# A transformer block on eight cores: the first stream's transpose from its own product, Squares on ScalarE, and the dummies around the query product

## The chip, the cores and the metric

The kernel runs on all eight cores of one Trainium2 chip. Each core computes one batch element, and the cores do not exchange anything. The metric is the device time of the slowest core, in microseconds (us). A core has five engines that this kernel uses side by side: TensorE (PE; the load of its stationary operand is shown as PEld), VectorE (DVE), ScalarE (ACT), GpSimd (POOL) and the DMA queues, most of them issued by SyncE (SP). The engines wait for each other by semaphores.

## The reference

One batch element x has 128 tokens of 128 features; its context has 120 rows of 128 features. Four layers are added to x one after another:

```python
x = x + xattn0(ctx, ctx, layernorm(x))     # 16 heads of 8; output @ Wo.T + bo
x = x + moe(layernorm(x))                  # 2 shared experts, 16 routed, top 4, exact gelu
x = x + xattn1(layernorm(x), ctx, mask)    # one head, masked softmax, + bo
x = x + selfattn(layernorm(x))             # q, k, v each from a tree of 16 leaf MLPs
```

For each of q, k and v of the last layer a token walks down a tree of depth 4 (the sign of a node's score decides) to one of 16 leaves, and the leaf's MLP (128 to 64, ReLU, to 128) gives the result. The layer norm subtracts the mean and divides by the root of the mean square plus 1e-5.

## The kernel before

Everything is one tile of 128 tokens, so there are no loops over tiles. Each engine has its own instruction list, written out by hand, and the order in the lists with the semaphores between them is the schedule. All loads are issued at the start, in order of use. A product of f32 operands is two passes of TensorE.

`warm(count, width)` issues dummy products of zeros on TensorE, 512 columns wide unless said otherwise.

*Opening.* The stream x is centred (`x0b`), transposed (`X0T_P`, copied to `x0T` by ScalarE), and its rstd is spread by a second transpose (`RB0`, copied to `rb0`). The query product `QT0_P` (L547) takes `wqk` and `x0T`; VectorE multiplies it by `rb0` into `qT0`. The scores of four groups of heads (L553) and their transposed twins (L558) follow. Dummies stand between these products.

*Attention to the first stream.* VectorE takes maxima, TensorE subtracts them (`less_max`), ScalarE takes the exponentials (`probT`), TensorE sums them (`denominators`) and weights the values (`values`). VectorE forms `rden` and `onT`. `WOC_P` and `CVO_P` are the output weights multiplied by a centring matrix (identity minus 1/128), with one more column that gives the row mean; VectorE and ScalarE copy them to `woc` and `cvoc`. So the product `Y0` (L629) is already centred, and its last column is the mean.

*First stage (experts).* VectorE adds `Y0` and `x0b` into `xc[1]`. From there two branches go: `mean_square` on VectorE, then the power -1/2 on POOL (`rstd`, `rstd_of`, L223), spread by the transpose RB1; and the transpose of `xc[1]` (L634), copied by ScalarE (`xcT[1]`, shown as x1cT), which gives the router's logits (`LOG`, L638). `normalize` multiplies both into `xnT[1]` (x1nT). In between stand products for the second stage: `CTXW` (L626) gives `kT1` and `vT1` on ScalarE, `kT1` gives `CTXP` (L631, L635), and ScalarE copies that to `aK` and `cB`. ScalarE then takes `lexp` (the exponential of the logits), loads the table for gelu (L330) and takes five gelus; the up products are L651, the gated ones go to the down products L666.

*Second stage.* `xc[2]` and its transpose, masked scores, exponential, `p1T`; `vo` (context values times output weights), its sum and `vom` on POOL; the stream is kept multiplied by the softmax's sum (`diag`). `ZT` and `Z` are the third stream, transposed and plain.

*Third stage.* ScalarE copies `ZT` to `xcT[3]` (x3cT). TensorE begins the first eight up products of the trees with the stream not yet normalised (`ffn_up_raw`, L700) while VectorE copies `Z` to `xc[3]` and squares it, POOL takes rstd, and RB3 (L708) spreads it. With `xnT[3]` come the node scores (L711) and the other up products (L718). ScalarE adds the bias and applies ReLU (`bias_relu`, L356), 24 times. VectorE and POOL mask the result into `hid`; `ffn_down` (L733) adds up q, k and v. Chunks come in groups of four, two groups for each of the three nets; `s_net` counts finished nets.

*End.* `qT` (ScalarE), `kT` (VectorE), their scores (L759), the maximum, the exponential, its transpose (L763), `p2T`, `v` (VectorE), the last product (L767) and the output.

The order of TensorE's list between the attention and the experts before the change, in the code:

```python
pe.matmul(Y0[:, 0:DM], pc[:, C_BO0:C_BO0 + 1].broadcast_to([D, T]), center[:, :], start=True, stop=False)
pe.wait_ge(s_woc, 1)
pe.matmul(CVO_P[:, :], pv[:, V_WV:V_WV + 128], woc[:, :], start=True, stop=True).then_inc(s_cvop, 1)
for i, w in ((0, C_AK), (1, C_AV)):
    pe.matmul(CTXW[:, i * 128:i * 128 + S2], pc[:, w:w + 128], ctxT_sb[:, 0:S2], start=True, stop=True).then_inc(s_cp, 1)
```

## Time and profile before

| | |
|---|---|
| median of three runs | 44.14 us (44.06 to 44.19) |
| profiled execution | 44.09 us |
| its span, slowest core (3) | 42.1 us; all cores 41.4 to 42.1 |
| TensorE busy | 36.9 us, 88% of the span, 327 instructions |
| TensorE weight loads | 28.3 us, 67% |
| VectorE busy | 21.0 us, 50%, 63 instructions |
| ScalarE busy | 20.9 us, 50%, 63 instructions |
| GpSimd busy | 14.8 us, 35%, 43 instructions |
| table loads of ScalarE | 3 (L303 at 1.22, L330 at 16.20, L337 at 19.34), 1.28 us each |
| loads | 5.22 MB from HBM, the last one over near 20.5 us |

The span runs from the first to the last instruction of the slowest core; the 2 us beside it are outside every engine's work. Busy shares are averages over stages with different limits. TensorE's share holds dummies, and matmuls are pipelined, so that a row's duration is longer than the distance to the next. L12 means line 12 of the kernel. In a row, `out<-in` names tiles without their numbers, and `[0.9 <-PE bank L638]` says how long the engine was idle and what ended it.

### The profile page before, as it was taken

What the parts mean: (1) busy time and instruction counts of PE and PEld (TensorE: products, weight loads), DVE (VectorE), ACT (ScalarE), POOL (GpSimd) and SP (SyncE); (2) the same over time, 40 slices, a digit from 0 to 9 for tenths busy, and PEclk for the clock granted to TensorE, in tenths of its full rate; (3) what the DMA queues carried; (4) which work ended last, traced back from release to release, by engine and by line L of the source; (5) the groups of instructions that cost most, each with busy time, mean ns of one, the idle gap of its engine ahead of it and who ended that gap; (6) DMA issues with size and microseconds to landing.
All of it is one profiled execution on the core that took longest, in us unless ns stands there. A gap on an engine that the chain in (4) does not pass through costs nothing.

```text
span 42.0 us, 910 instructions; the slowest of 8 cores (41.4 to 42.1 us)
## 1 busy us (share of the span) xinstructions
PE 36.9 (88%) x327; PEld 28.3 (67%) x327; DVE 21.0 (50%) x63; ACT 20.9 (50%) x63; POOL 14.8 (35%) x43
## 2 busy tenths in 40 slices
PE   0999999989999987999999699999999999798400
PEld 0326444876987676999653289877999999695200
DVE  0007210899874539279725666276916517622310
ACT  0849520069505358999751520004999999042000
POOL 4995456000096198844350002700280190000000
PEclk9999999999999999999999999999999999999999
DMA  0131996999899899999860000000000000000002
GB/s 0 35 100 13 209 105 206 307 240 267 208 324 382 246 308 363 339 374 363 327 257 12 0 0 16 8 0 0 8 0 0 0 0 0 0 0 0 0 3 59
DMA packets 1504, 5.34 MB, mean 127 GB/s; under 512 B 175, under 2 KB 860, under 8 KB 1244
## 3 DMA queue, kind: packets, MB, share of 16 engines
q1 hardware_dynamic: 1356, 5.21, 41.9%
q10 hardware_dynamic: 144, 0.08, 0.7%
q8 instruction: 2, 0.03, 0.4%
q14 instruction: 2, 0.02, 0.1%
HBM read 5.22 MB, written 0.07 MB: 126 GB/s over the span
## 4 chain that ended last, share of the span: by engine, by line
PE 60%; ACT 17%; DVE 13%; issue 3%; DVEq 0%
ACT biased L356 16%; PE bank L528 10%; PE bank L651 5%; PE bank L666 5%; PE bank L572 5%; PE bank L700 5%; DVE negmax L389 4%; PE bank L733 3%; PE bank L553 3%; PE bank L718 3%; PE bank L565 2%; DVE hid L509 2%; PE bank L536 1%; PE bank L690 1%; PE bank L767 1%
## 5 line engine op out<-in xcount | busy, mean ns | idle before, releaser
L528 PE MATMUL bank<-zero 128*128 128x512 f16 (+1 forms) x18 | 7.0, 492 | 1.0 <-DVE zero L393 1.0
L356 ACT ACTIVATE biased<-bank,pc 128x128 f32<-128x128 f32 x16 | 4.3, 391 | 3.9 <-PE bank L718 3.9
L718 PE MATMUL bank<-x3nT,w_sb 128*128 128x128 f32 x32 | 4.3, 283 | 0.0
L509 DVE TENSOR_TENSOR hid<-biased,taken 128x512 f32<-128x512 f32 x4 | 2.8, 699 | 3.0 <-ACT biased L356 3.0
L297 POOL TENSOR_TENSOR hid<-biased,taken 128x512 f32<-128x512 f32 x2 | 2.3, 1159 | 5.3 <-ACT biased L356 5.3
L718 PEld LDWEIGHTS bank<-x3nT,w_sb 128*128 128x128 f32 x32 | 3.8, 191 | 0.3 <-issue 0.2
L223 POOL TENSOR_TENSOR rstd<-ve,minushalf 128x1 f32<-128x1 f32 x3 | 1.7, 568 | 6.4 <-DVE ve L377 6.4
L314 ACT ACTIVATE probT<-bank 120x512 f32<-120x512 f32 x4 | 2.3, 597 | 3.4 <-PE bank L565 3.3
L528 PEld LDWEIGHTS bank<-zero 128*128 128x128 f16 x18 | 2.2, 129 | 2.4 <-issue 1.1
L733 PE MATMUL bank<-hid,w_sb 128*128 128x128 f32 x32 | 3.8, 276 | 0.0
L733 PEld LDWEIGHTS bank<-hid,w_sb 128*128 128x128 f32 x32 | 3.7, 192 | 0.0
L389 DVE TENSOR_REDUCE negmax<-bank 128x4 bf16<-128x480 f32 x4 | 2.4, 650 | 1.2 <-PE bank L553 1.2
L651 PE MATMUL bank<-x1nT,up_sb 128*128 128x128 f32 x18 | 2.4, 279 | 0.2 <-DVE x1nT L385 0.2
L356 ACT ACTIVATE biased<-scaled,pc 128x128 f32<-128x128 f32 x8 | 2.4, 404 | 0.0
L651 PEld LDWEIGHTS bank<-x1nT,up_sb 128*128 128x128 f32 x18 | 2.2, 191 | 0.4 <-issue 0.4
L267 POOL TENSOR_TENSOR downc<-down_sb,downc 128x768 f32<-128x768 f32 (+1 forms) x2 | 2.3, 1156 | 0.1
L733 PE MATMUL bank<-w_sb,hid 128*128 128x128 f32 x16 | 2.3, 276 | 0.0
L700 PE MATMUL bank<-x3cT,w_sb 128*128 128x128 f32 x16 | 2.2, 281 | 0.0
L700 PEld LDWEIGHTS bank<-x3cT,w_sb 128*128 128x128 f32 x16 | 2.0, 194 | 0.1
L666 PE MATMUL bank<-downc,gated 128*128 128x129 f32 x16 | 2.0, 280 | 0.0
L733 PEld LDWEIGHTS bank<-w_sb,hid 128*128 128x128 f32 x16 | 2.0, 191 | 0.0
L452 DVE TENSOR_TENSOR gated<-gelu,bank 128x256 f32<-128x256 f32 x4 | 1.4, 415 | 1.1 <-ACT gelu L333 1.1
(183 smaller groups left out, 74.0 us busy)
## 6 DMA issues: line engine op xcount, KB each, us to landing
w_sb<-in_w SPq DMA_DIRECT2D x2, 1536.0 KB, 14.4
down_sb<-in_down SPq DMA_DIRECT2D x1, 576.0 KB, 6.0
up_sb<-in_up SPq DMA_DIRECT2D x1, 576.0 KB, 8.5
pc<-in_packc SPq DMA_DIRECT2D x1, 318.0 KB, 6.7
pv<-in_packv SPq DMA_DIRECT2D x1, 192.0 KB, 2.6
leafb_sb<-in_leafb SPq DMA_DIRECT2D x1, 192.0 KB, 8.8
xw<-in_x ACTq DMA_DIRECT2D x1, 74.0 KB, 2.3
ctxT_sb<-in_ctxT SPq DMA_DIRECT2D x1, 64.0 KB, 2.1
```

Source lines behind the costliest of these rows:

```text
L267: pool.tensor_tensor(downc[:, c0:c1, 0:D], down0_sb[:, c0:c1, :], downc[:, c0:c1, D:DM].broadcast_to([128, c1 - c0, D]), ALU.subtract).the ...
L297: pool.tensor_tensor(hid[:, 4 * g:4 * g + 4, :], biased[:, 4 * g:4 * g + 4, :], taken_of(g), ALU.mult).then_inc(s_hp, 1)
L314: act.activation(probT[:, p, :], SCT[p][0:S2, :], ACT.Exp, scale=SCALE).then_inc(s_p, 1)
L356: last = act.activation(biased[:, k, :], scaled[:, k, :] if g < RAW else FUP[g % 4][:, k % 4 * T:(k % 4 + 1) * T], ACT.Relu, bias=pc[:, C_ ...
L389: dve.tensor_reduce(negmax[:, p, :], SC[p][:, 0:GROUPS * S2].rearrange("t (j k) -> t j k", k=S2), AX.X, ALU.max, negate=True).then_inc(s_n ...
L509: dve.tensor_tensor(hid[:, 4 * g:4 * g + 4, :], biased[:, 4 * g:4 * g + 4, :], taken_of(g), ALU.mult).then_inc(s_hv, 1)
L528: pe.matmul(where[:, 0:width], zero[:, :].broadcast_to([128, 128]), zero[:, :].broadcast_to([128, width]), start=True, stop=True)
L651: last = pe.matmul(UP[i][:, (c - c0) * T:(c - c0 + 1) * T], up0_sb[:, c * 128:(c + 1) * 128], src[:, :], start=True, stop=True)
L666: return pe.matmul(Y1[:, 0:DM], src[:, c, :], downc[:, c, :], start=first, stop=last)
L700: done = pe.matmul(FUP[c // 4][:, c % 4 * T:(c % 4 + 1) * T], w1_sb[:, c * 128:(c + 1) * 128], xcT[3][:, :], start=True, stop=True)
L718: last = pe.matmul(FUP[g % 4][:, i * T:(i + 1) * T], w1_sb[:, c * 128:(c + 1) * 128], xnT[3][:, :], start=True, stop=True)
L733: return pe.matmul(FACC[net][:, 0:128], *((w, act) if net < 2 else (act, w)), start=start, stop=stop)
```

## The change

The parts, in the order of time:

- The dummy ahead of the query product has 128 columns and not 512, the one behind it 512 and not 384.
- The tables with a mean column get one more column ahead of it (`DM` is 130; column `AT_MEAN - 1` holds the root of D times eps), so that a plain mean square over 129 columns contains eps. `epsden` and its two steps go.
- The output bias comes with `packv`. ScalarE makes `x0Tb`, the transposed stream with the bias. `Y0` begins with `x0Tb` times the centring matrix, so it holds the whole first stream, and a twin `Y0T` is its transpose. VectorE copies `Y0T` to `xcT[1]` and `Y0` to `xc[1]`; the transpose of `xc[1]` and the add go.
- The mean squares 1 and 3 are taken by ScalarE from PSUM (Square with accumulator).
- On TensorE `CVO_P` stands ahead of the second denominators, CTXW behind `Y0T`, the logits ahead of L631, RB1 ahead of L635; the two `vo` products go behind the down products, where two dummies stood.
- On ScalarE `vo` comes behind `xcT[2]`, the table load for Exp directly behind the gelus. On POOL `rstd_of(2)` comes ahead of `vom`.
- RB3 comes behind five raw chunks and not six.
- `kT` is copied by ScalarE; the last four chunks of `ffn_down` all stand ahead of the transpose of `p2`.
- `x3full` takes a second step on POOL, which adds the mean of x.

```diff
@@ POOL
+            pool.memset(epscol[:, :], (D * EPS) ** 0.5).then_inc(s_epscol, 1)
+            pool.memset(center[:, D:AT_MEAN], 0.0).then_inc(s_center, 1)
+            pool.memset(center[:, AT_MEAN:DM], 1.0 / D).then_inc(s_center, 1)
...
+            rstd_of(2)
             pool.wait_ge(s_cpr, 5)
-            pool.tensor_scalar(vom[:, D:DM], vosum[:, :], 1.0 / D, None, ALU.mult).then_inc(s_vom, 1)
...
-            rstd_of(2)
...
+            pool.tensor_scalar(x3part[:, :], xc[3][:, 0:D], xc[3][:, AT_MEAN:DM], p1rec[:, :], ALU.add, ALU.mult).then_inc(s_x3p, 1)
+            pool.wait_ge(s_x3p, 1)
+            pool.tensor_scalar(x3full[:, :], x3part[:, :], mv[:, 0:1], None, ALU.add).then_inc(s_x3f, 1)
@@ ScalarE
+            def mean_square(i, psum):
+                act.activation(square[i][:, :], psum[:, 0:AT_MEAN], ACT.Square, scale=D ** -0.5, accum_out=ve[:, i:i + 1]).then_inc(s_ve, 1)
...
+            act.wait_ge(s_x0T, 1)
+            act.wait_ge(s_pvl, 16)
+            act.activation(x0Tb[:, :], x0T[:, :], ACT.Identity, bias=pv[:, V_BO:V_BO + 1]).then_inc(s_x0Tb, 1)
...
+            act.wait_ge(s_y0, 1)
+            mean_square(1, Y0)
+            act.wait_ge(s_cp, 2)
+            act.activation(kT1[:, :], CTXW[:, 0:S2], ACT.Identity, bias=pc[:, C_BK:C_BK + 1]).then_inc(s_cpr, 1)
+            act.activation(vT1[:, :], CTXW[:, 128:128 + S2], ACT.Identity, bias=pc[:, C_BV:C_BV + 1]).then_inc(s_cpr, 1)
             act.wait_ge(s_cp, 4)
             act.activation(aK[:, :], CTXP[:, 0:S2], ACT.Copy).then_inc(s_cpr, 1)
             act.activation(cB[:, :], CTXP[:, 128:128 + S2], ACT.Copy).then_inc(s_cpr, 1)
...
+            act.wait_ge(s_av, 1)
+            mean_square(3, Z)
...
+            act.wait_ge(s_net, 2)
+            act.activation(kT[:, :], FACC[1][:, 0:T], ACT.Copy).then_inc(s_k, 1)
@@ VectorE
-            dve.tensor_tensor(xc[1][:, :], Y0[:, 0:DM], x0b[:, :], ALU.add).then_inc(s_xc, 1)
-            mean_square(1)
+            dve.wait_ge(s_y0T, 1)
+            dve.tensor_copy(xcT[1][:, :], Y0T[:, 0:T]).then_inc(s_xcT, 1)
+            dve.wait_ge(s_ve, 1)
+            dve.tensor_copy(xc[1][:, :], Y0[:, 0:DM]).then_inc(s_xc, 1)
...
-            dve.wait_ge(s_av, 1)
+            dve.wait_ge(s_ve, 3)
             dve.tensor_copy(xc[3][:, :], Z[:, 0:DM]).then_inc(s_xc, 1)
-            mean_square(3)
...
-            dve.tensor_copy(kT[:, :], FACC[1][:, 0:T]).then_inc(s_k, 1)
@@ TensorE
-            warm(1)
+            warm(1, width=128)
             pe.wait_ge(s_wqk, 1)
             pe.wait_ge(s_x0T, 1)
             pe.matmul(QT0_P[:, 0:T], wqk[:, :], x0T[:, :], start=True, stop=True).then_inc(s_qp, 1)
-            warm(1, width=384)
+            warm(1)
...
             denominators(1)
+            pe.wait_ge(s_woc, 1)
+            pe.matmul(CVO_P[:, :], pv[:, V_WV:V_WV + 128], woc[:, :], start=True, stop=True).then_inc(s_cvop, 1)
+            denominators(2)
             values(0)
-            denominators(2)
+            denominators(3)
             values(1)
-            denominators(3)
             values(2)
             values(3)
...
+            pe.wait_ge(s_x0Tb, 1)
+            pe.matmul(Y0[:, 0:DM], x0Tb[:, :], center[:, :], start=True, stop=False)
+            pe.wait_ge(s_epscol, 1)
+            pe.matmul(Y0[:, D:AT_MEAN], ident[:, :], epscol[:, :], start=False, stop=False)
+            pe.matmul(Y0T[:, 0:T], center[:, 0:D], x0Tb[:, :], start=True, stop=False)
             pe.wait_ge(s_onT, 1)
             pe.wait_ge(s_cvoc, 1)
             pe.matmul(Y0[:, 0:DM], onT[:, :], cvoc[:, :], start=False, stop=True).then_inc(s_y0, 1)
+            pe.matmul(Y0T[:, 0:T], cvoc[:, 0:D], onT[:, :], start=False, stop=True).then_inc(s_y0T, 1)
+            pe.wait_ge(s_pc, 16)
+            for i, w in ((0, C_AK), (1, C_AV)):
+                pe.matmul(CTXW[:, i * 128:i * 128 + S2], pc[:, w:w + 128], ctxT_sb[:, 0:S2], start=True, stop=True).then_inc(s_cp, 1)
+            pe.wait_ge(s_xcT, 1)
+            pe.matmul(LOG[:, 0:EXPERTS], xcT[1][:, :], pc[:, C_RT:C_RT + EXPERTS], start=True, stop=True).then_inc(s_lg, 1)
             pe.wait_ge(s_cpr, 1)
             pe.matmul(CTXP[:, 0:S2], pc[:, C_AQ:C_AQ + 128], kT1[:, :], start=True, stop=True).then_inc(s_cp, 1)
+            pe.wait_ge(s_r, 1)
+            pe.transpose(RB1[:, 0:T], rstd[:, 1:2].broadcast_to([T, 128]), ident[:, :]).then_inc(s_rb, 1)
             pe.matmul(CTXP[:, 128:128 + S2], pc[:, C_BQ:C_BQ + 1].broadcast_to([128, 128]), kT1[:, :], start=True, stop=True
                       ).then_inc(s_cp, 1)
...
-            ffn_up_raw(4, 6)
+            ffn_up_raw(4, 5)
             pe.wait_ge(s_r, 3)
             pe.transpose(RB3[:, 0:T], rstd[:, 3:4].broadcast_to([T, 128]), ident[:, :]).then_inc(s_rb, 1)
-            ffn_up_raw(6, 8).then_inc(s_raw, 1)
+            ffn_up_raw(5, 8).then_inc(s_raw, 1)
...
-            ffn_down(5, 0, 2)
+            ffn_down(5)
             pe.wait_ge(s_se, 1)
             pe.transpose(P2T_P[:, 0:T], p2[:, :], ident[:, :]).then_inc(s_spT, 1)
-            ffn_down(5, 2, 4)
```

## Rows read from the trace of the kernel before

**Rows 1.** Span and mean granted clock of three cores.
```profile
core 0: 41.4 us, clock 0.998
...
core 2: 42.0 us, clock 1.000
core 3: 42.1 us, clock 0.985
```

**Rows 2.** Timeline, core 0, TensorE, opening: start, duration (us), engine, line, operation.
```profile
4.85 0.38 PE L528 MATMUL bank<-zero 128*128 128x512 f16 x1
```

**Rows 3.** Timeline, core 3, all engines, opening.
```profile
4.49 0.28 ACT L308 ACTIVATE x0T<-bank 128x128 f32<-128x128 f32 x1
...
4.95 0.63 PE L528 MATMUL bank<-zero 128*128 128x512 f16 x1
...
5.38 0.64 PE L547 MATMUL bank<-x0T,wqk 128*128 128x128 f32 x2
...
6.40 1.20 PE L553 MATMUL bank<-keys_by,qT 32*128 32x480 f32 x8
```

**Rows 4.** Timeline, core 2, TensorE, opening.
```profile
6.46 1.09 PE L553 MATMUL bank<-keys_by,qT 32*128 32x480 f32 x8
```

**Rows 5.** Chain that ended last, core 3: start, us, what.
```profile
29.02 6.55 ACT biased L356 x24
```

**Rows 6.** Timeline, core 3, all engines, first stage.
```profile
13.39 0.46 PE L629 MATMUL bank<-cvoc,onT 128*128 128x129 f32 x2
13.40 0.36 ACT L320 ACTIVATE kT<-bank,pc 128x120 f32<-128x120 f32 x1 [0.16 <-PE bank L626]
...
14.66 0.57 POOL L223 TENSOR_TENSOR rstd<-ve,minushalf 128x1 f32<-128x1 f32 x1 [1.29 <-DVE ve L377]
...
14.88 0.27 ACT L324 ACTIVATE aK<-bank 128x120 f32<-128x120 f32 x1
...
15.04 0.27 ACT L325 ACTIVATE cB<-bank 128x120 f32<-128x120 f32 x1
...
15.87 0.28 DVE L385 TENSOR_TENSOR x1nT<-x1cT,bank 128x128 f32<-128x128 f32 x1
...
15.97 0.22 ACT L327 ACTIVATE lexp<-lshift 128x16 f32<-128x16 f32 x1 [0.66 <-DVE lshift L432]
...
16.20 1.28 ACT L330 ACT_TABLE_LOAD   x1
...
18.22 1.42 DVE L452 TENSOR_TENSOR gated<-gelu,bank 128x256 f32<-128x256 f32 x4 [1.06 <-ACT gelu L333]
...
18.70 2.05 PE L666 MATMUL bank<-downc,gated 128*128 128x129 f32 x16
18.96 0.27 ACT L336 ACTIVATE vo<-bank 120x128 f32<-120x128 f32 x1
```

**Rows 7.** Timeline, core 3, all engines, third stage.
```profile
25.20 1.41 PEld L700 LDWEIGHTS bank<-x3cT,w_sb 128*128 128x128 f32 x12
...
25.32 0.29 DVE L484 COPY x3c<-bank 128x129 f32<-128x129 f32 x1 [0.41 <-PE bank L695]
...
26.09 0.56 POOL L223 TENSOR_TENSOR rstd<-ve,minushalf 128x1 f32<-128x1 f32 x1 [4.02 <-DVE ve L377]
...
27.48 0.42 PE L711 MATMUL bank<-x3nT,pc 128*45 128x128 f32 x2
```

**Rows 8.** Timeline, core 3, all engines, TensorE alone for the first row.
```profile
34.42 1.53 PE L733 MATMUL bank<-hid,w_sb 128*128 128x128 f32 x12
...
36.21 0.28 DVE L511 COPY kT<-bank 128x128 f32<-128x128 f32 x1
...
37.97 0.33 PE L763 MATMUL bank<-ident,p 128*128 128x128 f32 x1
...
38.79 0.29 DVE L517 COPY v<-bank 128x128 f32<-128x128 f32 x1 [0.68 <-PE bank L733]
...
39.23 0.46 PE L767 MATMUL bank<-v,p2T 128*128 128x128 f32 x2 [0.47 <-DVE v L517]
```

More of the change, by code:

```diff
@@ L22 @@
 B, T, D = 8, 128, 128
-DM = D + 1
+AT_MEAN = D + 1
+DM = D + 2
 S2 = 120
@@ L50 @@
 C_P1 = C_P0 + 1
-C_BO0 = C_P1 + 1
-C_BO1 = C_BO0 + 1
+C_BO1 = C_P1 + 1
 C_M = C_BO1 + 1
@@ L91, in build @@
         wqt, wqk = sb("wqt", [128, HEADS, HD]), sb("wqk", [D, D])
-        x0T, rb0, qT0 = sb("x0T", [D, T]), sb("rb0", [128, T]), sb("qT0", [128, T])
+        x0T, x0Tb, rb0, qT0 = sb("x0T", [D, T]), sb("x0Tb", [D, T]), sb("rb0", [128, T]), sb("qT0", [128, T])
         keys_by = sb("keys_by", [128, GROUPS, S2])
@@ L105, in build @@
         xnT = [None, sb("x1nT", [D, T]), None, sb("x3nT", [D, T])]
-        square, ve = sb("square", [T, D]), sb("ve", [T, 4])
+        square, ve = [sb(f"square{i}", [T, AT_MEAN]) for i in range(4)], sb("ve", [T, 4])
         top8, rest = sb("top8", [T, 8]), sb("rest", [T, EXPERTS])
@@ L137, in build @@
                                        sb("p2T", [T, T]))
-        x3full, out_sb = sb("x3full", [T, D]), sb("out_sb", [T, D])
+        x3part, x3full, out_sb = sb("x3part", [T, D]), sb("x3full", [T, D]), sb("out_sb", [T, D])
         s_x, s_ct, s_tree, s_pvl, s_pc = (
@@ L291, in _ @@
             pool.wait_ge(s_ar, 1)
-            pool.tensor_scalar(x3full[:, :], xc[3][:, 0:D], xc[3][:, D:DM], p1rec[:, :], ALU.add, ALU.mult).then_inc(s_x3f, 1)
+            pool.tensor_scalar(x3part[:, :], xc[3][:, 0:D], xc[3][:, AT_MEAN:DM], p1rec[:, :], ALU.add, ALU.mult).then_inc(s_x3p, 1)
+            pool.wait_ge(s_x3p, 1)
+            pool.tensor_scalar(x3full[:, :], x3part[:, :], mv[:, 0:1], None, ALU.add).then_inc(s_x3f, 1)
             pool.wait_ge(s_taken, 1)
@@ L317, in _ @@
             act.activation(cvoc[:, :], CVO_P[:, :], ACT.Copy).then_inc(s_cvoc, 1)
-            for i, dst, kw in ((0, kT1, {"bias": pc[:, C_BK:C_BK + 1]}), (1, vT1, {"bias": pc[:, C_BV:C_BV + 1]})):
-                act.wait_ge(s_cp, 2)
-                act.activation(dst[:, :], CTXW[:, i * 128:i * 128 + S2], ACT.Identity, **kw).then_inc(s_cpr, 1)
-            act.wait_ge(s_xcTp, 1)
-            act.activation(xcT[1][:, :], XT1[:, 0:T], ACT.Copy).then_inc(s_xcT, 1)
+            act.wait_ge(s_y0, 1)
[3 more added lines that the diff above has]
+            act.activation(vT1[:, :], CTXW[:, 128:128 + S2], ACT.Identity, bias=pc[:, C_BV:C_BV + 1]).then_inc(s_cpr, 1)
             act.wait_ge(s_cp, 4)
@@ L374, in mean_square @@
                 dve.wait_ge(s_xc, i)
-                if i == 3:
-                    dve.wait_ge(s_epsden, 2)
-                dve.tensor_tensor_reduce(square[:, :], xc[i][:, 0:D], xc[i][:, 0:D], 1.0 / D, epsden[:, :] if i == 3 else EPS, ALU.mult, ALU.add,
+                dve.tensor_tensor_reduce(square[i][:, :], xc[i][:, 0:AT_MEAN], xc[i][:, 0:AT_MEAN], 1.0 / D, 0.0, ALU.mult, ALU.add,
                                          ve[:, i:i + 1]).then_inc(s_ve, 1)
@@ L539, in _ @@
             pe.wait_ge(s_x0c, 1)
-            pe.transpose(X0T_P[:, 0:T], x0b[:, 0:D], ident[:, :]).then_inc(s_x0Tp, 1)
+            pe.transpose(X0T_P[:, 0:T], x0c[:, :], ident[:, :]).then_inc(s_x0Tp, 1)
             warm(1, width=384)
@@ L614, in _ @@
             denominators(1)
+            pe.wait_ge(s_woc, 1)
+            pe.matmul(CVO_P[:, :], pv[:, V_WV:V_WV + 128], woc[:, :], start=True, stop=True).then_inc(s_cvop, 1)
+            denominators(2)
             values(0)
-            denominators(2)
+            denominators(3)
             values(1)
-            denominators(3)
             values(2)
             values(3)
-            pe.wait_ge(s_pc, 16)
-            pe.matmul(Y0[:, 0:DM], pc[:, C_BO0:C_BO0 + 1].broadcast_to([D, T]), center[:, :], start=True, stop=False)
-            pe.wait_ge(s_woc, 1)
-            pe.matmul(CVO_P[:, :], pv[:, V_WV:V_WV + 128], woc[:, :], start=True, stop=True).then_inc(s_cvop, 1)
-            for i, w in ((0, C_AK), (1, C_AV)):
-                pe.matmul(CTXW[:, i * 128:i * 128 + S2], pc[:, w:w + 128], ctxT_sb[:, 0:S2], start=True, stop=True).then_inc(s_cp, 1)
+            pe.wait_ge(s_x0Tb, 1)
[3 more added lines that the diff above has]
+            pe.matmul(Y0T[:, 0:T], center[:, 0:D], x0Tb[:, :], start=True, stop=False)
             pe.wait_ge(s_onT, 1)
@@ L647, in moe_up @@
                 c0, c1 = GELUS[i]
+                if UP[i] is CTXW:
+                    pe.wait_ge(s_cpr, 2)
                 if UP[i] is LOG:
```

98 lines of the change are left out of this document (43 added, 55 removed).

## The prediction

> **What bounds the kernel now.** I read the span of each core first, because the time is that of the slowest core: core 0 needs 41.4 us, core 2 42.0 and core 3 42.1 [rows 1]. Then I looked for the place where they part, in TensorE's opening. A dummy of 512 columns takes 0.63 us in core 3, and the product behind it starts 0.43 after it (4.95 to 5.38 [rows 3]): 512 columns in 0.43 us are the 1.2 GHz level. In core 0 the same dummy takes 0.38 in all [rows 2], less than the columns alone would need at that level, so it ran at 2.4 GHz. The mean granted clock of a core (0.998 and 0.985 [rows 1]) does not show this, the durations do. Core 3's scores take 1.20 us from 6.40, core 2's 1.09 from 6.46 [rows 3, 4]: in core 3 the clock rises only inside them. From the scores' start to the end of the span core 2 needs 35.5 us and core 3 35.7, so nothing behind the scores parts these two but that 0.11. The slowest core is decided in the opening.
>
> Then I followed the chain of work that ended last. No engine is the bound throughout. The one long piece is ScalarE's 24 bias-and-ReLU steps, 6.55 us without a break from 29.02 [rows 5]; the rest goes from engine to engine. So in each stage the question is what comes last before the next can start.
>
> **Opening.** The dummy before the query product L547 shrinks from 512 to 128 columns. At core 3's level 384 columns are 0.32 us, which brings L547 from 5.38 to 5.06. Its input `x0T` is there at 4.77 [rows 3]. The dummy behind it grows by 128 columns, 0.11 us, and is over near 5.95; the scores wait for `qT0`, at 6.08, so it costs nothing. The scores start 0.32 us earlier, but in core 3 more of them lie before the clock's rise. Before, that cost 0.11. At half speed half the time before the rise is lost, so the rise lies near 6.62, and from 6.08 the loss is 0.27: 0.16 more. Bounds: -0.16 (core 3 with the same rise) to -0.32 (core 2, whose clock has risen before). I take **-0.20**, near core 3, the slowest.
>
> **Attention to the first stream.** (a) `CVO_P` moves ahead of the second denominators. Before, a `values` step of the same length stood there, so the last denominators, and with them `rden` and `onT`, stay. (b) The new first halves (`x0Tb` times the centring matrix, the column of eps, the transposed product) are six passes. A pass costs 0.11 to 0.12 us (twelve weight loads of L700 in 1.41 us [rows 7]), together 0.7. They take the place of eight passes that stood before L629 and are moved (`CVO_P`, CTXW, the bias), and L629 waits for `onT` anyway. So they cost nothing; without that cover, 0.7. (c) L629 stays at 13.39 and is done in time for 13.88, as before. Its transposed twin, two more passes, is done near 14.04.
>
> Now two branches. Mean square: before, an add on VectorE, a square and the read of its accumulator, to POOL's rstd at 14.66 [rows 6]. After, one Square of ScalarE from PSUM at 13.90. The trace has no Square; the nearest row is `vo` (L336, a Copy from PSUM with accumulator: 0.27, with its read some 0.36). Lower bound 0.27 (the row without a read), upper 0.46 (0.1 more, as `kT` at 0.36 shows against `aK` at 0.27 for a bias from memory). With 0.36 rstd starts at 14.35 and, by its 0.57, ends at 14.91. The stream itself: the transposed product is copied on VectorE from 14.07 to 14.35; before it was transposed and then copied to 14.94. So the logits come near 14.4 and top8 near 14.8. `x1nT` waits for RB1, which is queued behind L631, so behind `kT1`. And `kT1` is later, since CTXW now stands behind L629 and its twin: four passes from 13.84, done at 14.46, so `kT1` runs 14.49 to 14.85 and not from 13.40. L631 loads at 14.90, RB1 runs 15.13 to 15.45, `x1nT` starts about 15.53 and not 15.87: **0.34 us earlier**.
>
> Is this on the path? The up products would start 0.34 earlier. But the down products at 18.70 wait for `gated` (18.22, 0.42 each), that for the gelus, these for the table load at 16.20, and this for `lexp` at 15.97 in ScalarE's queue [rows 6]. Ahead of `lexp` stand `aK` and `cB`, which wait for L635, now behind RB1: 15.28 to 15.68. So `aK` starts 15.71, `cB` 0.16 later (as 14.88 and 15.04 before), `lexp` 0.16 after that, 16.03: 0.06 later than before, although its input is there near 15.3. The 0.34 is lost in ScalarE's queue, and the stage is **+0.06** (bounds: -0.28 if `lexp` comes so much earlier that the up products are the limit, +0.20 if the Square takes 0.46 and four hand-overs 0.01 more each).
>
> The trace has three table loads of 1.28 us (L303, L330, L337), although Copy, Identity and Relu run beside Exp and Gelu; I take it that Square needs none. The Trainium skill ("ScalarE: Activation LUTs", "Table sets: the hidden batching unit") says that cheap functions are in every set as filler. By that the sum stays; with a load of its own it would be 1.28 us more before `ve` and again before `lexp`.
>
> **Second stage.** Two accumulated products for `vo` (four passes, 0.46) stand where two dummies stood (0.22 each at this level). `vo` and `vom` come later, near 22.1 and 23.1, under the softmax, over 1 us before the products ahead of 25.20 that need them. **0**; beyond that cover it would show in full.
>
> **Third stage.** Before: copy 25.32, square on VectorE, rstd on POOL 26.09 to 26.65, RB3, `x3nT`, node product L711 at 27.48 [rows 7]. After: Square from PSUM at 25.31, rstd 25.75 to 26.32, RB3 at 26.42 behind ten raw passes from 25.20, `x3nT` to 27.13. TensorE itself has sixteen raw passes and RB3 from 25.20: 17 times 0.117 gives 27.19. The node product starts at 27.20: **-0.28** (bounds -0.18 with a Square of 0.46, -0.33 if TensorE's passes were no limit). ScalarE's long run behind it moves with it. The second step of `x3full` on POOL ends long before `hid`: 0.
>
> **End.** `kT` leaves VectorE, where it stood behind the last `hid`, for ScalarE behind `qT`, free near 35.7. It needs the second net, whose last pass ends at 35.95 [rows 8]. So `kT` runs 35.98 to 36.26 and not 36.21 to 36.50, and L759 loads 0.23 earlier, at 36.38. Then its two passes and twelve of L733 (four moved ahead of the transpose) take 14 times 0.117, to 38.0: the transpose L763 is where it was (37.97), and so is `p2T`, to 38.62. But `v`, before from 38.79 to 39.08, has its last four passes ahead of the transpose and is ready at 38.49. L767 waits for `p2T` instead: 38.78 and not 39.23. **-0.45** (bounds -0.20 if the transpose slips by 0.25, the two passes by which my count can be off, and -0.60 if `kT`'s net is ready earlier).
>
> **The sum.** -0.20 + 0.06 - 0.28 - 0.45 = -0.87 us. The profiled execution took 44.09 us with a span of 42.1, the median of the three runs is 44.14. From that: **43.27 us**.
>
> **Rivals.**
> - *The first stage's gain passes* (0.12). For it: `lexp`'s input is there 0.7 us before it. Against it: the written order. -0.28 for +0.06: 42.93 us.
> - *The end and the third stage give less* (0.20): TensorE's passes come last, Square takes 0.46. For it: the transpose has no slack in my count. -0.20 and -0.18: 43.62 us.
> - *The opening gives nothing* (0.07): the clock rises later by as much as the product comes earlier. 43.47 us.
> - *The clock rises only after the scores* (0.05), the slower side. The place is the gap between query product and scores, with 256 fewer dummy columns around it. Scores of 2.18 us and not 1.09: 43.47 + 1.09 = 44.56 us. It decides from a loss of 1.0 us, a rise 2 us behind the scores' start. For it: core 3's clock rises inside its scores already. Against it: TensorE stands still no longer than before. The Trainium skill ("TensorE: Matmul & The Clock Gate", "Part 1: The HAM clock gate") states that the throttle is the default and that activity lifts it; by that rule fewer dummies speak against this change, and cores 0 and 3 do show both levels for one program.
> - *Square needs a table of its own* (0.05): 2.56 us in the first stage, over 45.5 us.
> - *Nothing moves* (0.06): another wait takes each gain, 44.1 us.
> - The forecast has 0.45, and a range of its own of 43.1 to 43.45.
>
> A difference of 0.3% (0.13 us) is about what can be told from none. Faster: 0.45 + 0.12 + 0.20 + 0.07 = 0.84; within it 0.06; slower 0.10. The range goes from 42.85 (the first rival, with more of the opening) to 43.95, short of the last three rivals; some 0.17 is left out.
>
> **What would show it.** In the slowest core: scores near 6.1 us; `kT1` near 14.3, `lexp` near 15.8 (0.2 less for the opening) with `aK` and `cB` directly ahead of it; down products near 18.55; no fourth table load; from down products to node product 0.28 us less than 8.78; `kT` on ScalarE; L767 released by `p2T` and not by `v`. The prediction is wrong if `lexp` comes much earlier or later, if the last transpose is late, or if dummies still step by 0.43 us after the scores begin.

## The result and the profile after

| | before | after |
|---|---|---|
| median | 44.12 us (18 runs) | 43.89 us (18 runs) |
| ratio of after to before | | 0.9942, 95% interval 0.9925 to 0.9958 |
| profiled execution, its span | 44.09, 42.1 | 43.81, 41.7 |
| instructions of TensorE, VectorE, ScalarE, GpSimd | 327, 63, 63, 43 | 330, 57, 68, 47 |
| table loads of ScalarE | 3 | 3 |

The kernel became faster, by 0.25 us. The forecast was 0.87 us. So the sign and the range held, and the size did not: more than two thirds of the expected gain did not come. The rest of this document looks for the missing 0.62 us. Ratios and mean spans leave out executions in which one half of the chip was disturbed, and steps are read in undisturbed cores; medians take in every run.

Span and mean granted clock of the cores in the changed kernel (before, these cores had 41.4, 42.0 and 42.1 [rows 1]):

```profile
core 0: 41.2 us, clock 1.000
...
core 2: 41.2 us, clock 1.000
core 3: 41.7 us, clock 1.000
```

Timeline of core 3 after the change, opening, TensorE and the steps that feed it. It answers to [rows 3]. In all fences of this kind the columns are start (us), duration (us), engine, line, operation.

```profile
5.10 0.31 PE L534 MATMUL bank<-zero 128*128 128x128 f16 x1
5.10 0.55 PEld L553 LDWEIGHTS bank<-x0T,wqk 128*128 128x128 f32 x2
5.20 0.74 PE L553 MATMUL bank<-x0T,wqk 128*128 128x128 f32 x2
...
5.98 0.29 DVE L421 TENSOR_TENSOR qT<-bank,rb 128x128 f32<-128x128 f32 x1 [1.21 <-PE bank L553]
...
6.33 1.11 PE L559 MATMUL bank<-keys_by,qT 32*128 32x480 f32 x8
```

The dummy behind the query product in core 3 before the change, TensorE (the product itself started at 5.38 [rows 3]):

```profile
5.81 0.53 PE L528 MATMUL bank<-zero 128*128 128x384 f16 x1
```

The query product (now L553) comes right behind the short dummy, but it takes longer: the next dummy starts 0.54 us after it (5.20 to 5.74), before the same step took 0.43. Its two weight loads no longer lie under a long dummy. From RB0 to the scores it is 1.50 us where it was 1.71. So of the 0.32 us that the columns were worth, 0.21 came.

Timeline of core 3 after the change, end of the attention, TensorE alone:

```profile
10.38 0.43 PE L578 MATMUL bank<-probT,ones 120*32 120x128 f32 x8
10.74 0.49 PE L622 MATMUL bank<-woc,pv 128*128 128x130 f32 x2
11.16 0.43 PE L578 MATMUL bank<-probT,ones 120*32 120x128 f32 x8
11.40 0.40 PE L578 MATMUL bank<-probT,vpad 120*32 120x128 f32 x8
```

The same place in core 3 before the change (L565 is `less_max`):

```profile
9.83 0.43 PE L572 MATMUL bank<-probT,ones 120*32 120x128 f32 x8
10.19 0.43 PE L565 MATMUL bank<-identh,negmax 128*120 128x128 f16 x4
10.55 0.43 PE L572 MATMUL bank<-probT,ones 120*32 120x128 f32 x8
10.79 0.40 PE L572 MATMUL bank<-probT,vpad 120*32 120x128 f32 x8
```

`120*32` is a step that writes through 32 columns of the array at a time, `128*120` and `128*128` are steps over the full width. From one narrow step to the next it is 0.24 us (11.16 to 11.40). Into the wide step `CVO_P` (L622) it is 0.36 although the step before it is the same, and out of it 0.42, although `CVO_P` has only two passes, which take 0.22 between wide steps. The rows of before have the same 0.36 at each change of width (9.83 to 10.19 to 10.55) and 0.24 without one (10.55 to 10.79). This is where the forecast had put a zero.

The same core, first stage, all engines (before: [rows 6]):

```profile
13.43 0.49 PE L636 MATMUL bank<-cvoc,onT 128*128 128x130 f32 x2
...
13.96 0.28 ACT L306 ACTIVATE square<-bank 128x129 f32<-128x129 f32 x1 [2.41 <-PE bank L636]
14.13 0.20 ACT L306 ACTIVATION_READ_ACCUMULATOR square<-bank 128x1 f32 x1
...
14.47 0.57 POOL L223 TENSOR_TENSOR rstd<-ve,minushalf 128x1 f32<-128x1 f32 x1 [1.22 <-ACT square L306]
14.62 0.36 ACT L331 ACTIVATE kT<-bank,pc 128x120 f32<-128x120 f32 x1 [0.29 <-PE bank L640]
...
15.18 0.29 DVE L444 TENSOR_SCALAR lshift<-bank,top,rstd 128x16 f32<-128x16 f32 x1
...
15.73 0.29 DVE L397 TENSOR_TENSOR x1nT<-x1cT,bank 128x128 f32<-128x128 f32 x1 [0.25 <-PE bank L646]
15.88 0.27 ACT L334 ACTIVATE aK<-bank 128x120 f32<-128x120 f32 x1 [0.65 <-PE bank L647]
...
16.04 0.27 ACT L335 ACTIVATE cB<-bank 128x120 f32<-128x120 f32 x1
...
16.19 0.22 ACT L337 ACTIVATE lexp<-lshift 128x16 f32<-128x16 f32 x1
...
16.43 1.28 ACT L340 ACT_TABLE_LOAD   x1
...
18.92 2.06 PE L671 MATMUL bank<-downc,gated 128*128 128x130 f32 x16 [0.17 <-DVE gated L464]
```

Here the mechanism is the one that was forecast: `aK` and `cB` stand directly ahead of `lexp`, ScalarE waited 0.65 us for `aK`'s input, and `lexp` follows at once, although its own input (the shifted logits `lshift`, over at 15.47 on VectorE) had been there for 0.7 us. No table load was added for Square. The Trainium skill ("ScalarE: Activation LUTs", "Table sets: the hidden batching unit") says that cheap functions (relu, copy, identity and abs stand there as examples) are in every set as filler. Square behaves like one of them here: three loads before and after.

Third stage and end, the same core (before: [rows 7] and [rows 8]):

```profile
25.43 1.38 PE L707 MATMUL bank<-x3cT,w_sb 128*128 128x128 f32 x10
25.55 0.28 ACT L306 ACTIVATE square<-bank 128x129 f32<-128x129 f32 x1 [0.17 <-PE bank L702]
...
26.00 0.56 POOL L223 TENSOR_TENSOR rstd<-ve,minushalf 128x1 f32<-128x1 f32 x1 [2.66 <-ACT square L306]
...
27.53 0.42 PE L718 MATMUL bank<-x3nT,pc 128*45 128x128 f32 x2
...
36.04 0.28 ACT L378 ACTIVATE kT<-bank 128x128 f32<-128x128 f32 x1 [0.26 <-PE bank L740]
...
38.30 0.29 DVE L523 COPY v<-bank 128x128 f32<-128x128 f32 x1 [0.36 <-PE bank L740]
38.41 0.28 ACT L382 ACTIVATE p2T<-bank 128x128 f32<-128x128 f32 x1 [0.67 <-PE bank L770]
...
38.73 0.49 PE L773 MATMUL bank<-v,p2T 128*128 128x128 f32 x2 [0.36 <-ACT p2T L382]
```

`kT` is on ScalarE, `v` is ready before `p2T`, and the last product (L773) is released by `p2T`. From the raw passes to the node product it is 2.10 us where it was 2.28.

Step by step, means over the cores of the two traces (us). The first row is core 3 alone, since the clock was still low at this place in it in both traces. The second leaves core 3 out, where the clock rose inside the scores (6.51 before, 6.75 after):

| step | before | after | difference | forecast |
|---|---|---|---|---|
| RB0 to scores, core 3 | 1.71 | 1.50 | -0.21 | -0.32, less 0.12 for the clock |
| scores to `onT`, the other cores | 6.39 | 6.72 | +0.33 | 0 |
| `onT` to the `Y0` product | 0.48 | 0.35 | -0.13 | 0 |
| `Y0` product to `lexp` | 2.59 | 2.76 | +0.17 | +0.06 |
| `lexp` to down products | 2.73 | 2.73 | 0 | 0 |
| down products to `xc[2]`'s transpose | 2.44 | 2.44 | 0 | 0 |
| second stage | 4.07 | 4.07 | 0 | 0 |
| raw passes to node product | 2.28 | 2.10 | -0.18 | -0.28 |
| node product to first bias step | 1.54 | 1.54 | 0 | 0 |
| first bias step to L766 (before L759) | 7.62 | 7.39 | -0.23 | -0.23 |
| L766 to L773 (before L759 to L767) | 2.59 | 2.27 | -0.32 | -0.22 |
| L773 to output | 0.55 | 0.59 | +0.04 | 0 |

The span of the slowest core, as a mean over the runs of the control below and of the kernel before beside them, went from 42.2 to 41.75 us: -0.45 (41.72 in the first measurement). The time outside the span (the run's time less its slowest span) went from 2.00 to 2.18: +0.18 (2.16 in the first measurement). That second part was not in the forecast at all.

### The profile page after: what moved, and what is told of

It is laid out like the page before. It is cut to its first block, busy times and chain, and to the rows that moved or that the text cites. A ratio compares the mean times of both kernels' runs of the same rounds, so it can differ in the third digit from the quotient of the medians.

```text
span 41.7 us, 916 instructions; the slowest of 8 cores (41.1 to 41.7 us)
## 1 busy us (share of the span) xinstructions
PE 36.7 (88%) x330; PEld 28.5 (68%) x330; DVE 20.4 (49%) x57; ACT 22.0 (53%) x68; POOL 15.5 (37%) x47
## 3 DMA queue, kind: packets, MB, share of 16 engines
q1 hardware_dynamic: 1356, 5.21, 42.1%
## 4 chain that ended last, share of the span: by engine, by line
PE 74%; DVE 9%; ACT 8%; issue 2%; DVEq 0%
PE bank L740 13%; PE bank L534 10%; PE bank L725 10%; PE bank L578 5%; PE bank L671 5%; PE bank L707 5%; DVE negmax L401 4%; ACT L340 3%; PE bank L559 3%; PE bank L571 2%; PE bank L542 2%; PE bank L553 1%; PE bank L773 1%; PE bank L697 1%; PE bank L644 1%
## 5 line engine op out<-in xcount | busy, mean ns | idle before, releaser
L534 PE MATMUL bank<-zero 128*128 128x512 f16 (+2 forms) x16 | 6.2, 495 | 1.0 <-DVE zero L405 1.0
L656 PE MATMUL bank<-x1nT,up_sb 128*128 128x128 f32 x18 | 2.4, 279 | 0.3 <-DVE x1nT L397 0.3
L656 PEld LDWEIGHTS bank<-x1nT,up_sb 128*128 128x128 f32 x18 | 2.2, 191 | 0.5 <-issue 0.5
L671 PE MATMUL bank<-downc,gated 128*128 128x130 f32 x16 | 2.1, 281 | 0.2 <-DVE gated L464 0.2
L671 PEld LDWEIGHTS bank<-downc,gated 128*128 128x128 f32 x16 | 1.9, 190 | 0.4 <-DVE gated L464 0.4
```

The source lines that it names most:

```text
L534: pe.matmul(where[:, 0:width], zero[:, :].broadcast_to([128, 128]), zero[:, :].broadcast_to([128, width]), start=True, stop=True)
L656: last = pe.matmul(UP[i][:, (c - c0) * T:(c - c0 + 1) * T], up0_sb[:, c * 128:(c + 1) * 128], src[:, :], start=True, stop=True)
L671: return pe.matmul(Y1[:, 0:DM], src[:, c, :], downc[:, c, :], start=first, stop=last)
```

## The experiments

All ratios are to the kernel before, from runs on the same chip, with 95% intervals. The expectations are quoted as they stood before each run. A run of the changed kernel itself stood among them as the control:

> The changed kernel unaltered, as the reference for the runs beside it. Expected again 0.25 us below the kernel before (ratio 0.994), from scores to onT 6.72 to 6.75 us in cores whose clock has risen before the scores, and 0.35 us from onT's start to the product behind it.

Measured: 43.95 us, ratio 0.9941 (0.9919 to 0.9963), span 41.75, outside it 2.185. The same as the first measurement. Its slowest core, core 6, also shows the clock's rise by itself. Timeline of core 6, TensorE:

```profile
6.18 1.48 PE L559 MATMUL bank<-keys_by,qT 32*128 32x480 f32 x8
```

The scores take 1.09 us in the cores whose clock rose before them, and scores to `onT` 6.73. Here they take 1.48 and 7.13, a loss of 0.4 us; core 3 of the first trace lost 0.02 (1.11). The prediction had reckoned with 0.27.

### Where CVO_P stands

**Behind the values**, the rest as in the changed kernel.

```diff
-            pe.matmul(CVO_P[:, :], ...)   # behind denominators(1)
...
             values(3)
+            pe.matmul(CVO_P[:, :], ...)
```

> Undoes one part: CVO_P (L622) goes back behind the last values, ahead of x0Tb's product. Theory A (a full-width product between the 32-column ones costs more than its two passes, since the engine has to drain from one form to the other on both sides): from scores to onT 6.39 us and not 6.72 in cores with an early clock, but cvoc comes last before L636 again, so 0.13 us of it is given back; the whole 0.15 to 0.2 us faster than the changed kernel. Rival B (the longer way from scores to onT comes from ScalarE or the clock, not from CVO_P's place): 6.72 stays, and the time with it or 0.1 us slower for the late cvoc.

Measured: 43.57 us, ratio 0.9870 (0.9836 to 0.9904), span 41.37. Scores to `onT` 6.27 us, `onT` to product 0.52. Together 6.79; 7.07 in the changed kernel and 6.87 before. Up to the down products it is 12.21 us, against 12.57 in the changed kernel and 12.19 before: the early place costs the changed kernel 0.36 us there. One core of this trace, core 2, kept 6.78 from scores to `onT`, because of another wait that is shown under *The end*. Timeline of core 3, TensorE, with `CVO_P` at L628:

```profile
10.71 0.42 PE L578 MATMUL bank<-probT,ones 120*32 120x128 f32 x8
10.95 0.84 PE L578 MATMUL bank<-probT,vpad 120*32 120x128 f32 x24
11.72 0.49 PE L628 MATMUL bank<-woc,pv 128*128 128x130 f32 x2
12.05 0.39 PE L630 MATMUL bank<-center,x0Tb 128*128 128x130 f32 x2
12.27 0.28 PE L632 MATMUL bank<-epscol,ident 128*128 128x1 f32 x2
```

Two wide passes now take 0.22 us (12.05 to 12.27), and 0.33 (11.72 to 12.05) where they come first behind the narrow ones.

**Between a wide step and a narrow one**, behind `less_max(3)` and ahead of `denominators(1)`, where the width changes anyway.

```diff
             less_max(3)
+            pe.matmul(CVO_P[:, :], ...)
             denominators(1)
-            pe.matmul(CVO_P[:, :], ...)
```

> CVO_P directly behind less_max(3), ahead of the second denominators, so that it stands next to products of its own full width. Theory A: no further change of form is paid; its two passes (0.22 us) lie in time that the last denominators wait for the last exponential anyway, so from scores to onT 6.4 to 6.5 us, and from onT to L636 0.35 us as now: 0.25 to 0.35 us faster than the changed kernel. Rival B (what counts is that CVO_P's passes stand ahead of the last denominators, wherever): 6.72 as in the changed kernel, same time.

Measured: 43.71 us, ratio 0.9877 (0.9838 to 0.9916), span 41.46. Scores to `onT` 6.45, `onT` to product 0.35, together 6.79, and 12.29 up to the down products. In this place the early `CVO_P` costs within 0.1 us as much as the late one.

**The order alone, in the kernel before.**

```diff
             denominators(1)
+            pe.matmul(CVO_P[:, :], ...)
+            denominators(2)
             values(0)
-            denominators(2)
+            denominators(3)
             values(1)
-            denominators(3)
             values(2)
...
-            pe.matmul(CVO_P[:, :], ...)   # behind Y0's first product
```

> The kernel before with one part of the change alone: CVO_P ahead of the second denominators, the denominators and values in the changed kernel's order. Theory A (a full-width product between 32-column ones costs more than its passes): from scores to onT 6.7 us and not 6.39, 0.13 us of it given back since cvoc is early, so 0.15 to 0.2 us slower than the kernel before; the time outside the span stays at the 2.02 us of the kernel before. Rival B (the way got longer by the other parts, x0Tb on ScalarE above all): 6.4 us, and 0.1 us faster than before.

Measured: 44.48 us, ratio 1.0083 (1.0053 to 1.0113), scores to `onT` 6.73, `onT` to product 0.35. Timeline of core 3, TensorE:

```profile
9.95 0.43 PE L572 MATMUL bank<-probT,ones 120*32 120x128 f32 x8
10.30 0.49 PE L616 MATMUL bank<-woc,pv 128*128 128x129 f32 x2
10.72 0.43 PE L572 MATMUL bank<-probT,ones 120*32 120x128 f32 x8
10.96 0.40 PE L572 MATMUL bank<-probT,vpad 120*32 120x128 f32 x8
```

The same distances (0.35, 0.42, 0.24) in a kernel with nothing else changed. So one wide step between narrow ones delays the last denominators by 0.33 us, gives 0.13 back because `cvoc` is early, and costs this kernel 0.24 in the span (42.40, beside 42.16). The Trainium skill ("TensorEngine Tiling (Array Packing)", "Tiling Modes") says that changing the tiling mode drains TensorE. The traces agree in the cost, though they do not show the drain itself: each change of width costs 0.11 to 0.20 us beyond the passes. In the place ahead of `denominators(1)` it is a change that happens with or without `CVO_P`. Another 0.08 us of the longer time lies outside the span (2.08, before 2.00), and that part stays unexplained.

### The first stage

**`lexp` ahead of `aK` and `cB`**, which go behind the gelus.

```diff
-            act.activation(aK[:, :], CTXP[:, 0:S2], ACT.Copy)
-            act.activation(cB[:, :], CTXP[:, 128:128 + S2], ACT.Copy)
...              # lexp, table load, five gelus
+            act.activation(aK[:, :], CTXP[:, 0:S2], ACT.Copy)
+            act.activation(cB[:, :], CTXP[:, 128:128 + S2], ACT.Copy)
```

> The copies aK and cB move on ScalarE from ahead of lexp to behind the gelus; nothing else changes. Theory C (the first stage is held by ScalarE's list: aK and cB wait for L647, and lexp, the table load and the gelus queue behind them): lexp starts 0.11 us behind lshift, 0.7 us earlier than now, and the down products 0.3 to 0.5 us earlier, then held by the up products; the time falls by 0.3 to 0.5 us against the changed kernel. Rival D (the down products are held by TensorE and the gate, not by ScalarE's list): lexp earlier, down products within 0.1 us of where they are, no change of the time.

Measured: 43.52 us, ratio 0.9834 (0.9796 to 0.9873), span 41.30. Timeline of core 3, all engines:

```profile
15.06 0.22 ACT L334 ACTIVATE lexp<-lshift 128x16 f32<-128x16 f32 x1 [0.27 <-DVE lshift L444]
15.28 0.29 DVE L397 TENSOR_TENSOR x1nT<-x1cT,bank 128x128 f32<-128x128 f32 x1 [0.25 <-PE bank L646]
15.29 1.28 ACT L337 ACT_TABLE_LOAD   x1
...
17.66 0.83 ACT L340 ACTIVATE gelu<-bank 128x256 f32<-128x256 f32 x2 [0.17 <-PE bank L656]
...
18.13 1.06 PE L671 MATMUL bank<-downc,gated 128*128 128x130 f32 x8
```

`lexp` is now ahead of `x1nT`, the last gelus wait for the up products (L656), and from the product to the down products it is 5.15 us and not 5.50. The down products themselves then run 0.10 us shorter up to `xc[2]`'s transpose (2.34, not 2.44). The gain of the first stage was there and stood in ScalarE's queue.

**Both mean squares on VectorE again**, read from the copy of `Y0` or `Z`.

```diff
-            mean_square(1, Y0)      # ScalarE, from PSUM
-            mean_square(3, Z)
+            dve.tensor_copy(xc[1][:, :], Y0[:, 0:DM]).then_inc(s_xc, 1)
+            mean_square(1)          # VectorE
...
+            mean_square(3)
```

> The changed kernel with both mean squares on VectorE again, behind a copy from PSUM, as in the kernel before. Theory: from L636 to POOL's rstd 1.3 us instead of 1.04, and rstd of the third stage 0.35 us later, so 0.3 to 0.5 us slower in the span than the changed kernel. The time outside the span is 2.17 us in the changed kernel and 2.02 in the kernel before: theory G (it comes with the Square function) expects 2.02 here, rival H (it comes with something else, such as two more semaphores or the input columns) expects 2.17.

Measured: 44.27 us, ratio 1.0018 (0.9993 to 1.0044), span 42.02, outside 2.19. Against the changed kernel `x1nT` and `lexp` are 0.06 later behind the product, and the node product 0.27 behind the first raw pass. So Square is worth 0.27 us in the third stage and next to nothing in the first, and it is not what lengthened the time outside the span.

### The opening

**The old dummies in the changed kernel**, 512 columns ahead and 384 behind.

```diff
-            warm(1, width=128)
+            warm(1)
             pe.matmul(QT0_P[:, 0:T], wqk[:, :], x0T[:, :], ...)
-            warm(1)
+            warm(1, width=384)
```

> The changed kernel with the dummies around the query product as before (512 ahead, 384 behind). Theory E (at the slow level the short dummy saves 0.21 us and not 0.32, because the weight loads of the query product are no longer hidden behind it, and half of it is lost again where the clock rises inside the scores): from RB0 to the scores 1.71 us instead of 1.50 in late cores, 1.14 instead of 1.09 in early ones; the slowest core 0.1 us slower than the changed kernel. Rival F (the full 0.32 us at the slow level arrive at the end): 0.25 to 0.3 us slower.

Measured: 43.98 us, ratio 0.9968 (0.9949 to 0.9988), span 41.81. RB0 to scores 1.71 us in the cores with the low clock, 1.50 in the changed kernel. Three cores in which the clock rose on the way show 1.28 to 1.44, and none of this trace had it up from the start. The whole edit of the dummies is worth 0.12 us by the ratios, and about half of it shows in the span. The two intervals overlap (0.9919 to 0.9963 for the changed kernel), so this size is rough.

**No dummy ahead of the query product.**

```diff
-            warm(1, width=128)
             pe.matmul(QT0_P[:, 0:T], wqk[:, :], x0T[:, :], ...)
```

> The changed kernel with no dummy at all ahead of the query product. Theory E (with the short dummy the query product is held by its own weight loads, not by the dummy's columns): at the slow level from RB0 to the scores 1.50 us as now, or 0.05 less. Rival (columns alone count): 0.11 us less, 1.39.

Measured: ratio 0.9892 (0.9821 to 0.9962) from two runs only (43.91 and 43.44 us), so a rough one; span 41.45. RB0 to scores 1.36 us with the low clock and 1.08 with the high one. Timeline of core 3:

```profile
4.91 0.50 PEld L552 LDWEIGHTS bank<-x0T,wqk 128*128 128x128 f32 x2
5.00 0.71 PE L552 MATMUL bank<-x0T,wqk 128*128 128x128 f32 x2
...
5.50 0.63 PE L534 MATMUL bank<-zero 128*128 128x512 f16 x1
...
6.10 1.40 PE L558 MATMUL bank<-keys_by,qT 32*128 32x480 f32 x8
```

The last 128 columns still gave 0.14 us where they are 0.11 at this level. So the expectation missed and its rival held: weight loads alone did not set the distance, although two loads and two passes take 0.50 to 0.54 here. With the earlier start the scores take 1.40 us and not 1.11, and the core's mean granted clock is 0.990 and not 1.000: part of what comes earlier ahead of the clock's rise is paid back inside the scores.

### The end

**`kT` on VectorE again.**

```diff
-            act.activation(kT[:, :], FACC[1][:, 0:T], ACT.Copy)
+            dve.tensor_copy(kT[:, :], FACC[1][:, 0:T])
```

> The changed kernel with kT copied by VectorE behind the last hid, as before. The prediction's step: L766 0.23 us later, all behind it 0.23 us later, so the whole 0.23 us slower than the changed kernel. Rival: the transpose of p2 has slack behind the twelve passes, and less than 0.1 us shows.

Measured: 44.21 us, ratio 1.0010 (0.9988 to 1.0033), span 42.00; first bias step to L766 7.63 us and not 7.39. This one instruction's engine is worth 0.24 us in the trace and 0.25 in the span, about all that the change brought as a whole.

**The last four chunks of `ffn_down` split again.**

```diff
-            ffn_down(5)
+            ffn_down(5, 0, 2)
             pe.transpose(P2T_P[:, 0:T], p2[:, :], ident[:, :])
+            ffn_down(5, 2, 4)
```

> The changed kernel with the last four weights' products behind the transpose of p2 again, as before; kT stays on ScalarE. The prediction's step: v comes last again, and L773 is 2.6 us behind L766 and not 2.27, so 0.3 us slower than the changed kernel. Rival (p2T holds L773 in either order): no change.

Measured: 44.38 us, the median of four runs, too few for a ratio. The trace shows L766 to L773 at 2.59 us, as before the change, and 2.27 in the changed kernel. In one core of this trace another wait came up in the attention. Timeline of core 1, VectorE:

```profile
10.77 1.35 DVE L428 TENSOR_REDUCE dsum<-down_sb 128x9 f32<-128x1152 f32 x1 [1.29 <-DMA down_sb<-in_down]
12.04 0.95 DVE L430 RECIPROCAL rden<-bank 128x128 f32<-128x128 f32 x1
13.02 0.29 DVE L433 TENSOR_TENSOR onT<-bank,rden 128x128 f32<-128x128 f32 x1
```

`dsum`, queued ahead of `rden`, waits for the load of `down_sb`, and `onT` with it. In such a core nothing that is gained ahead of it counts. It is not rare: in core 2 of the run with the late `CVO_P`, `dsum` starts at 10.41 behind the same load, and even the kernel before with two unused semaphores has three such cores (6.59 to 6.80 us from scores to `onT`, not 6.39). The traces of before and after and of the order alone have none, so it does not touch the readings above.

### The time outside the span

Every kernel above that is built on the changed one spends 2.14 to 2.23 us outside its span, whatever was undone. Two possible causes were run first, in the kernel before: two semaphores more, and one more column of packed weights.

```diff
+        s_unused = [sem("unused0"), sem("unused1")]
```

> The kernel before with two more semaphores that nobody uses, as many as the change adds. The time outside the span is 2.00 us in the kernel before and 2.16 to 2.20 in all forms of the changed kernel. If it comes with the count of semaphores, 2.17 here with the span unchanged, 0.17 us slower; if not, 2.00.

```diff
-        V_WV, V_WO, V_CTX, V_END = 0, 128, 256, 384
+        V_WV, V_WO, V_CTX, V_BO, V_END = 0, 128, 256, 384, 385
```

> The kernel before with one more, unused column in packv (385 instead of 384 per row), as the change has it. If the time outside the span comes with this input, 2.17 us and 0.17 us slower; if not, 2.00. Within the span nothing changes, since the first reader of packv on the path comes 5 us behind its landing.

Measured: ratios 0.9991 (0.9959 to 1.0022) and 0.9995 (0.9965 to 1.0026), outside 2.01 and 1.97. Neither is the cause. Then the length of each engine's list, again in the kernel before: three instructions more on TensorE, five on ScalarE, four on GpSimd.

```diff
-            warm(6)
+            warm(5)
+            warm(4, width=128)
```

> The kernel before with three more instructions on TensorE (the first six dummies as five of 512 columns and four of 128), as many as the change adds there. If the 0.18 us outside the span come with the length of TensorE's list, 2.18 us outside here, the span as before; if not, 2.00.

```diff
+            for i in range(5):
+                act.activation(pad[:, i:i + 1], tiny[:, 0:1], ACT.Copy)
```

> The kernel before with five more one-element copies on ScalarE behind its last one, as many instructions as the change adds there. If the 0.18 us outside the span come with the length of ScalarE's list, 2.18 us outside here; if not, 2.00.

```diff
+            for i in range(4):
+                pool.memset(pad[:, i:i + 1], 0.0)
```

> The kernel before with four more small memsets on POOL behind its last product, as many instructions as the change adds there. If the 0.18 us outside the span come with the length of POOL's list, 2.18 us outside here; if not, 2.00.

Measured: 1.0012 (0.9983 to 1.0041), 1.0039 (1.0012 to 1.0066) and 1.0053 (1.0034 to 1.0072). Outside the span 1.99, 1.98 and 2.17. Only GpSimd's four reproduce the 0.18, with no longer span (42.21). With ScalarE's five the mean span is 0.1 longer at the same median (42.20), which no run here explains; outside the span nothing changes. The changed kernel has exactly four more instructions on GpSimd. The counter-test takes its four new memsets away from GpSimd and gives them to VectorE:

```diff
-            pool.memset(epscol[:, :], (D * EPS) ** 0.5)
-            pool.memset(center[:, D:AT_MEAN], 0.0)
...
+            dve.memset(epscol[:, :], (D * EPS) ** 0.5)
+            dve.memset(center[:, D:AT_MEAN], 0.0)
...              # and the same for the zero columns of downc and vom
```

> The changed kernel with its four new memsets (eps column, and the zero columns of the centring matrix, downc and vom) on VectorE at its start instead of on POOL, so that POOL's list has as many instructions as in the kernel before. Theory (the 0.18 us outside the span come with the length of POOL's list): 2.00 us outside the span instead of 2.18, span as in the changed kernel, 0.18 us faster than it, ratio about 0.990 to the kernel before. Rival (it comes with something else of the change too): 2.18 stays.

Measured: 43.70 us, ratio 0.9905 (0.9866 to 0.9944), span 41.75 as in the changed kernel, outside 1.97. The 0.2 us are back. The ratio alone would not show it, as its interval overlaps that of the changed kernel.

### The versions that follow from it

`CVO_P` behind the values, `lexp` ahead of `aK` and `cB`, and RB1 ahead of L644:

```diff
+            pe.transpose(RB1[:, 0:T], rstd[:, 1:2].broadcast_to([T, 128]), ident[:, :])
             pe.matmul(CTXP[:, 0:S2], pc[:, C_AQ:C_AQ + 128], kT1[:, :], ...)
-            pe.transpose(RB1[:, 0:T], ...)
```

> The changed kernel with three edits together: CVO_P back behind the last values, aK and cB behind the gelus, and RB1 ahead of L644. The first two gave 0.38 and 0.43 us each. Theory (with aK and cB out of the way the down products are held by x1nT, 2.85 us behind it, and x1nT by RB1 behind kT1): RB1 ahead of L644 brings x1nT 0.2 us earlier, and the gains add: 0.9 to 1.0 us below the changed kernel, 43.0 us. Rival (the gelus or the gate hold the down products next): the third edit gives nothing, 43.15 us.

Measured: 42.99 us, ratio 0.9699 (0.9640 to 0.9757), span 40.68, outside 2.19. RB1's new place shows in `x1nT`, 2.02 us behind the product, where it was 2.23 with the late `CVO_P`; the down products follow at 4.87.

The same with the four memsets on VectorE:

> The same edit on the version with CVO_P behind the values, aK and cB behind the gelus and RB1 ahead of L644. Theory: 0.18 us below that version's 42.99, about 42.8 us. Rival: 42.99.

Measured: 42.72 us, ratio 0.9664 (0.9626 to 0.9701), span 40.72, outside 1.96. It is 1.4 us faster than the kernel before, and the fastest of all.

## Why the prediction was right or wrong

Faster was right, and 43.89 lies in the range; the size was wrong. That it lies in the range is partly luck: the two largest parts of the missing gain went to costs that the range was not made for. The missing 0.62 us, by the prediction's own steps (they add up to 0.60):

- **The time outside the span, 0.18.** The prediction made its sum against the span and took the 2 us beside it as fixed. The two padding runs on GpSimd, one each way, show that GpSimd's list sets it. Nothing in the trace of before showed that.
- **Attention, step (a), 0.20. This is the step that failed.** It priced `CVO_P` as a `values` step of the same length and left the two changes of width at nothing: +0.33 from scores to `onT`, where it had 0. The product behind came 0.13 closer, since before the change it had waited for `cvoc` and not, as the prediction had it, for `onT` alone. The rows to see the cost by were in the trace of before, and stand above. The order alone in the kernel before, and the late `CVO_P` in the changed one, show it from both sides (1.0083 and 0.9870).
- **First stage, 0.11.** That the stream's 0.34 would be lost in ScalarE's queue was right, and the run with `lexp` first shows it: from the product to the down products 5.15 us, where it was 5.32 before and 5.50 in the changed kernel. Against the kernel before that is 0.17 gained and not the 0.28 of the first rival. Of the sizes, `x1nT` came 0.18 earlier and not 0.34, and `lexp` 0.17 later and not 0.06. `kT1` started 1.19 us behind L636 where the sum had 1.10 (14.49 to 13.39), and RB1 started 0.32 behind L644 (15.03 to 15.35) where the sum had 0.23; the steps from there to `lexp` gave 0.06 back.
- **Opening, about 0.07.** The product takes 0.54 us without the long dummy over its weight loads, not 0.43 (0.50 with no dummy at all, so the loads explain only part of it). So -0.21 came and not -0.32. Of that, some 0.08 went to the clock's rise inside the scores. This 0.08 is what is left of the span after all other steps; in single cores the loss was anything from 0.02 to 0.4, so it is not settled.
- **Third stage, 0.10.** Square was priced right: rstd starts 0.57 us behind the first raw pass (25.43 to 26.00), where the sum had 0.55. TensorE's own passes set the node product, as reckoned, but its seventeen passes took 2.10 us (25.43 to 27.53), 0.124 each, and not 0.117. With the mean square on VectorE the stage is 0.27 longer, so the edit did its work.
- **End, -0.06.** Right in its steps: `kT` -0.23, the rest -0.32 and +0.04 where -0.22 was in the sum. L773 starts 0.04 us behind `p2T`'s end (38.69), and the sum had 0.16.
- **Second stage and table loads.** Both zeros held.

The rival with the nearest time is *nothing moves* (44.1), 0.21 us off, but not for its reason: the gains of the opening, the third stage and the end did reach the span, and met two costs that were in no rival. *The end and the third stage give less* (43.62) is 0.27 off, and of its two halves one held: the third stage gave less, though from TensorE's passes and not from a longer Square; the end did not.

## What to carry to other kernels

A product that uses the whole array, put between products on a part of it, is not priced by its passes: read the distance from step to step at a change of width in the trace, and put such a product where the width changes anyway or behind the narrow ones. A sum over the span needs a term for what lies outside it when GpSimd's list gets longer, and here memsets were cheaper on VectorE. Where the next instruction's input has long been there, the order of the queue holds the gain, and one swap can be worth more than the edit that prepared it: here two copies behind the gelus brought the span 0.45 us, as much as the whole change.

## What the runs showed of the hardware

- A change between 32-column and full-width products costs 0.11 to 0.20 us on TensorE beyond the passes, each way (steps of 0.33 to 0.42 us where two passes take 0.22).
- GpSimd's list going from 43 to 47 instructions adds about 0.2 us outside the span (1.98 to 2.17 in the kernel before; on the way back 2.18 to 1.97 and 2.19 to 1.96); three more on TensorE or five more on ScalarE add nothing there. Why, no run here shows.
- Two f32 passes with their weight loads take 0.50 to 0.54 us at the 1.2 GHz level when no dummy lies over the loads, and 0.43 under a long one (rows of the opening).
- The same scores take 1.09 us when TensorE's clock has risen before them, and 1.11 to 1.48 where it rises inside them.
- A Square of 128x129 from PSUM with accumulator takes 0.28 us and its read 0.20, which ends 0.37 after the Square's start (13.96 to 14.33), and needs no table load next to Exp and Gelu.
